# Last batch of a depthwise convolution: GpSimd in all tiles, two product buffers in the third batch's last places, one early repeated load

### Which function is being tuned?

```python
b, c, h, w = x.shape                       # 4, 192, 256, 256, float32
pooled = x.mean(axis=(2, 3))
t = pooled @ w1.T
t = gamma * (t - running_mean) * jax.lax.rsqrt(running_var + EPS) + beta
t = jax.nn.relu(t)
wt = t @ w2.T + b2
wt = wt.reshape(b * DIM, 1, K, K) * jnp.tile(MASK, (b, 1, 1, 1))
out = jax.lax.conv_general_dilated(x.reshape(1, b * c, h, w), wt, window_strides=(1, 1),
        padding=((1, 1), (1, 1)), feature_group_count=b * DIM, ...)
out = out + jnp.tile(bias, (b,))[None, :, None, None]
```

### Which lines change?

`NF` becomes 0, so that all tiles of the last batch but the final one go through ScalarE's product and GpSimd's sum. There are two product buffers instead of three. They lie in the places of the third batch's last two tiles (tiles 46 and 47), instead of those of the last batch's tiles 2, 3 and 4. So one repeated tile instead of three can be loaded at the change of batches. The three extra output buffers lie in the places of tiles 1, 3 and 5 instead of 6, 8 and 10.

```diff
-NF = 5
-Z_OF = (2, 3, 4)
-X_OF = (6, 8, 10)
-X_FROM = (8, 10, 12)
+NF = 0
+Z_OF = (-2, -1)
+X_OF = (1, 3, 5)
+X_FROM = (3, 5, 7)
...
-FREE_L = S - KL
+FREE_L = S - KL - ZS
...
-    left = [(i + 1) % S for i in range(KL, S)]
-    out = [(s, FIRST_L - FREE_L + k) for k, s in enumerate(left)]
+    left = [(i + 1) % S for i in range(KL, KL + FREE_L)]
+    out = [(s, FIRST_L - LEAD + k) for k, s in enumerate(left)]
...
-    return PLACES_L[j][1] if k < 5 else FIRST_L + X_OF[-1] + 1 + (k - 5) * 5 // 3
+    return PLACES_L[j][1] if k < len(X_OF) else FIRST_L + X_OF[-1] + 1 + (k - len(X_OF)) * 5 // 3
...
         def z_buf(n):
-            return slot(place(B - 1, Z_OF[(n - FIRST_L - NF) % ZS]))
+            return slot(place(B - 2, TPB + Z_OF[(n - FIRST_L - NF) % ZS]))
...
             def seed_last(n):
...
-                if n < FIRST_L + NF:
-                    left_taps(n, tile_ps[n % 2], TOP, ROWS, started)
-                else:
-                    act.activation(tile_ps[n % 2][:, TOP * W:], xt(n)[:, (TOP - 1) * W:FREE - W], ACT.Copy,
-                                   scale=tap(n, 1)).then_inc(started, 1)
+                act.activation(tile_ps[n % 2][:, TOP * W:], xt(n)[:, (TOP - 1) * W:FREE - W], ACT.Copy, scale=tap(n, 1))\
+                   .then_inc(started, 1)
...
             def z_last(n):
...
                 if k < ZS:
                     act.wait_ge(done, FIRST_L + Z_OF[k] + 1)
-                    act.wait_ge(edge_done, FIRST_L + Z_OF[k] + 2)
+                    if Z_OF[k] + 1:
+                        act.wait_ge(edge_done, FIRST_L + Z_OF[k] + 2)
                 else:
                     act.wait_ge(z_added, k - ZS + 1)
...
                     seed_last(n + 1)
                     top_last(n)
-                    if n + 1 >= FIRST_L + NF:
-                        z_last(n + 1)
+                    z_last(n + 1)
...
-                    if n < FIRST_L + NF:
-                        store(n)
-                    elif n > FIRST_L + NF:
+                    if n > FIRST_L:
                         store(n - 1)
...
                         seed_last(n + 1)
                         set_taps(b + 1, 1)
                         set_taps(b + 1, 2)
+                        z_last(n + 1)
...
             for n in range(FIRST_L, NT - 1):
                 ob, ps, x_n, k = out_buf(n), tile_ps[n % 2], xt(n), n - FIRST_L
                 dve.wait_ge(started, n + 1)
-                if k < NF:
-                    add_tap(ps[:, TOP * W:], x_n[:, (TOP - 1) * W:FREE - W], n, 1).then_inc(first_tap1, 1)
-                    dve.wait_ge(first_tap1, k + 1)
```

More of the change, by code:

```diff
@@ L303, in conv_kernel @@
         done = sem("done")
-        first_tap1 = sem("first_tap1")
         seed_tap0 = sem("seed_tap0")
@@ L343, in last_mat @@
                 return mats[:, (3 * (FIRST_L // TPG) + j) % MATS, :]
-            lo = place(B - 1, Z_OF[g - 1]) * FREE + j * P
+            lo = place(B - 2, TPB + Z_OF[g - 1]) * FREE + j * P
             return slots[:, lo:lo + P]
@@ L479, in last_matrix @@
                     gp.wait_ge(done, FIRST_L + Z_OF[g - 1] + 1)
-                    gp.wait_ge(edge_done, FIRST_L + Z_OF[g - 1] + 2)
                 else:
```

### Where does the old version spend its time?

How to read it: one execution, slowest core, us unless ns; L and a number is a source line. 1 busy time by engine, 2 the same in 40 slices (tenths; PEclk the granted TensorE clock), 3 DMA queues, 4 the chain that set the end, 5 groups by cost and what they waited for, 6 DMA issues and landing times.

```text
span 1245.8 us, 8292 instructions
## 1 busy us (share of the span) xinstructions
PE 991.8 (80%) x2648; PEld 472.3 (38%) x2648; DVE 908.8 (73%) x745; ACT 856.9 (69%) x855; POOL 165.9 (13%) x88
## 2 busy tenths in 40 slices
PE   0003999897789899899598889998949889899985
PEld 0003543343333544434243354343424335345544
DVE  0000888795778788889488788888948788999987
ACT  6888787732666778863366678885336666799985
POOL 0000100000000000100000000000000000499986
PEclk9999999999899899999889999999979999999998
DMA  9999999999999999999999999999999999799998
GB/s 396 423 422 420 375 409 427 426 427 426 427 426 426 407 373 427 427 426 426 426 426 427 427 406 396 427 426 427 426 426 428 426 425 360 285 418 418 422 418 366
DMA packets 70699, 514.57 MB, mean 413 GB/s; under 512 B 7936, under 2 KB 8704, under 8 KB 9088
## 3 DMA queue, kind: packets, MB, share of 16 engines
q1 hardware_dynamic: 42864, 312.71, 60.7%
q10 hardware_dynamic: 27792, 201.34, 38.5%
HBM read 312.69 MB, written 201.33 MB: 413 GB/s over the span
## 4 chain that ended last, share of the span: by engine, by line
DMA 61%; DVE 17%; ACT 13%; PE 4%; issue 3%; SPq 1%; POOL 0%; ACTq 0%; DVEq 0%; POOLq 0%
DMA out_dram<-outs 31%; DMA slots<-x_dram 29%; ACT outs L565 7%; DVE outs L863 6%; DVE tile_ps L863 5%; PE tile_ps L698 4%; ACT slots L519 4%; DVE outs L866 3%; DVE outs L885 2%; DMA out_dram<-slots 2%; DVE slots L866 1%; ACT outs L564 1%; SPq L424 1%; ACT slots L612 1%; POOL outs L494 0%
## 5 line engine op out<-in xcount | busy, mean ns | idle before, releaser
L698 PE MATMUL tile_ps<-slots,mats 128*128 128x510 f32 (+3 forms) x1894 | 817.4, 588 | 111.5 <-DVE outs L885 105.1
L863 DVE SCALAR_TENSOR_TENSOR outs<-slots,taps,outs 128x1020 f32<-128x1020 f32 (+1 forms) x432 | 553.7, 1282 | 179.7 <-ACT outs L565 168.9
L698 PEld LDWEIGHTS tile_ps<-slots,mats 128*128 128x128 f32 x1894 | 360.4, 194 | 561.4 <-issue 554.7
L519 ACT ACTIVATE slots<-slots 128x2048 f32<-128x2048 f32 x184 | 349.5, 1900 | 95.3 <-DMA slots<-x_dram 95.2
L565 ACT ACTIVATE outs<-slots,weights_sb,taps 128x2040 f32<-128x2040 f32 x144 | 298.4, 2072 | 0.0
L564 ACT ACTIVATE outs<-weights_sb 128x8 f32<-128x8 f32 x144 | 30.6, 212 | 238.6 <-DMA out_dram<-outs 222.6
L885 DVE TENSOR_TENSOR outs<-outs,tile_ps 128x1024 f32<-128x1024 f32 x144 | 174.8, 1214 | 9.8 <-PE tile_ps L698 9.1
L467 POOL TENSOR_SCALAR_AFFINE_SELECT mats<-taps 128x128 f32<-128x128 f32 x27 | 17.1, 652 | 916.5 <-PE tile_ps L698 548.7
L698 PE MATMUL tile_ps<-slots 128*128 128x255 f32 (+3 forms) x342 | 116.0, 488 | 7.4 <-ACT outs L588 2.9
L698 PE MATMUL tile_ps<-weights_sb 128*48 128x144 f32 x164 | 25.7, 312 | 116.0 <-ACT tile_ps L516 111.2
L863 DVE SCALAR_TENSOR_TENSOR tile_ps<-slots,taps,tile_ps 128x1530 f32<-128x1530 f32 (+3 forms) x54 | 96.7, 1791 | 3.0 <-ACT tile_ps L630 2.8
(11 more groups left out here) (50 smaller groups left out, 145.0 us busy)
## 6 DMA issues: line engine op xcount, KB each, us to landing
slots<-x_dram SPq DMA_DIRECT2D x283, 1024.0 KB, 19.9
out_dram<-outs ACTq DMA_DIRECT2D x171, 1024.0 KB, 9.1
out_dram<-slots ACTq DMA_DIRECT2D x20, 1024.0 KB, 13.2
slots<-x_dram SPq DMA_DIRECT2D x7, 2048.0 KB, 28.5
out_dram<-outs ACTq DMA_DIRECT2D x2, 512.0 KB, 6.8
halo<-x_dram SPq DMA_DIRECT2D x12, 64.0 KB, 21.1
weights_sb<-weights_dram SPq DMA_DIRECT2D x1, 461.5 KB, 24.6
```

The lines of the kernel that those rows point to most:

```text
L519: act.activation(x_t, x_t, ACT.Copy, accum_out=to).then_inc(pooled, 1)
L698: return nc.tensor.matmul(out_ap, lhsT, rhs, start=start, stop=stop)
L863: return V.scalar_tensor_tensor(o, xr, tap(n, k), o, ALU.mult, ALU.add)
```

### How fast was the old version?

| | |
|---|---|
| time, median of 3 runs | 1244.3 us (1242.62 to 1245.24) |
| profiled execution | 1247.56 us, span 1245.8 us |
| busy: TensorE / VectorE / ScalarE / GpSimd | 991.8 / 908.8 / 856.9 / 165.9 us |
| DMA | 514.57 MB, mean 413 GB/s |
| chain that ended last | DMA 61%, VectorE 17%, ScalarE 13%, TensorE 4% |

### Did it help?

The kernel needs nearly the same time, 0.21% less.

| | before | after |
|---|---|---|
| median | 1244.43 us (10 runs) | 1241.89 us (10 runs, 1238.03 to 1244.43) |
| ratio after / before | | 0.9979, 95% interval 0.997 to 0.9989 |
| profiled execution | 1247.56 us, span 1245.8 | 1243.09 us, span 1241.4 |

The change makes the kernel faster by 2.5 us; by the interval of the ratio that is 1.4 to 3.7 us.

What follows compares the result with a forecast made beforehand. The prediction took VectorE's passes and the DMA queues as close limits in the last batch: 9.3 us off the passes, of which reduced queue idling (11.5 to 7.5 us) lets some 4 through, likeliest 1240.5 us, range 1236.5 to 1245.

Steps and rivals of the forecast that it cites:

- That the queues bound the batch: Last batch, two-pass tiles: store plus about 0.6 repeated load takes 4.0 us at 418 GB/s, close to VectorE's 3.71 us.
- That the pass is the source: First five tiles of the last batch: one VectorE pass less each takes 5 x 1.85 = 9.3 us off the chain.
- How much the queues idle after the change: Last batch, 1040 to 1080 us: the queues' loss falls from 11.5 us to an estimated 7.5 us.
- the missing loads and GpSimd's sum: Start of the last batch: some 5 us idle before 1050 for want of loads, 2.5 before 1060 as the first store waits.
- the term that was to bring 4 us: Last batch, 1040 to 1080 us: less queue idling lets some 4 of the 9.3 us through.
- the stated range: Whole kernel: time between 1236.5 and 1245 us, likeliest 1240.5 us.
- That two product buffers would just hold: Last batch: the loop of product, seed, VectorE's tile and sum takes 10.4 us against 11.1 round three tiles.
- The tile of 3.95 us: Last batch: hand-over delays break the buffer loop, 43 tiles give back over 10 us, time 1247 us; slower had chance 0.12.

### Why the time fell by 2.5 us of the 9.3

**The main cause.** With two VectorE passes instead of three in the first five tiles, 5 x 1.85 = 9.3 us of passes are gone; but the DMA queues set the end of the last batch, and they win only the idle time that is filled. Where the queues were kept from being full, by half of each repeated load, the change was worth 4.7 us (1238.62 to 1233.93), and 7.9 us with a wait at the batch's start taken away too (1230.72). With full loads it was worth 2.5 us (1244.43 to 1241.89), and taking the wait at the start away brought nothing further (0.999 of before, 0.9974 to 1.0005, against 0.9979, 0.997 to 0.9989). What shows the cause is this last contrast, 7.9 us where the queues are not full against some 1 us (0.999) where they are; 4.7 against 2.5 alone lies within the spread.

**That the queues bound the batch: right.** The prediction took a tile's 1.6 transfers of 1.05 MB, 4.0 us at 418 GB/s, as the slower limit beside VectorE's 3.71. The traces bear it out: with full loads VectorE waits 5.3 us for stores after 1080 us before the change, 7.8 us after it, and 11.0 us once the start is quicker still; with half loads it waits for none. Loads are issued by SyncE and stores by ScalarE, and the two queues fill the same 16 DMA engines: in the kernel after 60.8% of those engines' span went to the one queue and 38.5% to the other. The Trainium skill, "DMA: Bandwidth & Descriptors", section "Issuing engines are not separate DMA queues", says that transfers run on the same 16 engines and interleave, whichever engine started them; these shares agree.

**That the pass is the source: right.** The places moved alone, with the third pass left in, left the time where it was, 1.001 (0.9994 to 1.0025).

**How much the queues idle after the change: the size was off.** The prediction held that of the kernel before's 11.5 us of idle transfer time between 1040 and 1080 us some 7.5 would remain, so that about 4 us come through. Measured in the same stretch and at the same 418 GB/s, 40 x (418 - 308) / 418 = 10.5 us remain. Before 1050 us it is 10 x (418 - 113) / 418 = 7.3 instead of 5, up to 1060 us another 3.6 instead of 2.5. From 1060 to 1080 us nothing is left, as the prediction had it: there the queues went from 265 and 223 GB/s to 425 and 424, which filled 8.3 us, but the start of the batch lost almost as much. Here is the hole (us, busy time of TensorE, its weight loads, VectorE, ScalarE and GpSimd, then TensorE's clock, the DMA share and GB/s):

```profile
1044.00:1052.00 8.00, 8.00 (x24) 5.21 (x23) 6.25 (x6) 5.61 (x6) 4.75 (x3) 0.83 0.00 0
```

For 8 us there is nothing to move. The one early load was issued at 1028.38 us and is done; the next repeated load, issued at 1051.08 us, needs the place of tile 0. By the kernel's waits that is free when VectorE has done the tile (1046.8 us), when its product is made (1044.7) and when TensorE has read its lower edge for tile 1. The first two are past by then, which leaves TensorE. It was through with tile 0's own rows at 1048.5 us, and the last of the matmuls that read tile 0's edge for tile 1 ended at 1051.0, just ahead of the load (timeline: start us, us, what):

```profile
1049.57 1.45 PE L692 MATMUL tile_ps<-slots,mats 128*128 128x510 f32 x3
```

This is read from the trace and the waits, not from a run. The prediction had priced the missing loads and GpSimd's sum, and had not asked when the first place comes free. It also left out the other side: before the change the queues were still not full from 1080 to 1120 us (402 GB/s; 425 after), 40 x 23 / 418 = 2.2 us. With 0.8 more up to 1200 us, where both kernels ran full and the traced executions differ a little in rate (423 and 422 GB/s after, 418 and 419 before), these two traces give 1.0 + 2.2 + 0.8 = 4.0 us, and the runs 2.5. So the term that was to bring 4 us brought 1.0, and what the prediction had at nothing brought the rest: that the time fell into the stated range is in part luck.

**That two product buffers would just hold: right.** GpSimd's sums start 3.71 us apart after the change, VectorE's pace (timeline of GpSimd):

```profile
1082.34 3.47 POOL L492 TENSOR_TENSOR slots<-slots 128x1536 f32<-128x1536 f32 x1 [0.24 <-DVE slots L860]
1086.05 3.46 POOL L492 TENSOR_TENSOR outs<-outs,slots 128x1536 f32<-128x1536 f32 x1 [0.24 <-DVE outs L860]
```

GpSimd waits for VectorE there, not the other way round. Later, where VectorE is held by stores, ScalarE waits for the sums, 5.8 us in all; with half loads it waits 0.2. So these waits come with the full queues, and a third product buffer in place of the early load, which took them away, did not help either (0.9993, 0.9977 to 1.0009). The tile of 3.95 us that was named as the way to a slower kernel did not come about; its own terms, 10.3 us given back against 9.3 saved, would also have made 1245.4 us and not 1247.

**A wait that the prediction did not name.** ScalarE stands 2.39 us at the fetch of tile 0's upper rows, behind TensorE's first tile. With three passes a tile such a wait, 3.53 us in the trace of before, hid behind VectorE's work; with two it holds the seed of tile 2 and costs VectorE 1.89 us in the trace of after, 4.05 us in that with half loads. It is worth 3.2 us where the queues are not full (1233.93 to 1230.72), and nothing where they are.

What stays open: whether filling the hole from 1044 to 1052 us would bring the rest of the gain. No kernel was run that frees tile 0's place sooner, nor one with two passes and all three early loads, so what the two held-back loads cost is not measured by itself.

### What carries over to other kernels?

Where compute and transfers lie close together, price a shorter compute by the transfer time that it fills: bytes left, divided by the full rate, plus the time in which the queues have nothing to do. A phase that makes its compute faster while its first loads wait for places needs the question "when does the first place come free, and on which engine" before any sum. And a stall that the trace shows is worth fixing only where it ends the chain: taking transfers out of the play (half of each load) tells in one run what the engines alone would gain.

### What did the runs show of the hardware?

TensorE's pace at the change of batches differs from trace to trace, and with it the wait for its first tile. In the trace of the changed kernel with half of each repeated load (us, busy time of TensorE, its weight loads, VectorE, ScalarE and GpSimd; the clock is third from the end):

```profile
1034.00:1038.00 4.00, 2.39 (x22) 2.30 (x22) 3.96 (x5) 4.00 (x4) 0.00 (x0) 1.00 0.74 306
...
1042.00:1050.00 8.00, 8.00 (x26) 6.51 (x27) 6.37 (x6) 4.44 (x6) 3.53 (x4) 0.50 0.14 58
```

From 1034 to 1038 us TensorE was busy 2.39 of 4 us at the full clock, and from 1042 to 1050 us it was granted 0.50 of it, the level of 1.2 GHz; ScalarE then waited 4.09 us for its first tile, against 2.39 us in the trace with full loads, where the clock from 1044 to 1052 us was 0.83 in the mean.

GpSimd's sums beside VectorE's passes cost VectorE nothing. The pass at 1046.66 us, which GpSimd's first sum overlaps from 1046.90 on, took 1.81 us; the one at 1042.95, with no sum beside it, took 1.82. The Trainium skill, "SBUF — State Buffer", section "Who interferes with whom", says that a VectorE instruction with at most one input in SBUF, outside its two-port modes, does not contend with GpSimd; these passes read one tensor from a place in SBUF and one from PSUM, and the trace agrees.
